# The up projection moved between pieces of the values, edge row turns and output matmuls

## The edit

`up` gets a gap on either side in more steps. In the first step of a group, half of the first value matmuls stands ahead of `up` and half behind it; in the second step one of the turns of the edges' second rows (`edge_transpose` 2) stands ahead and the other (3) behind; in the steps 29 to 38 two of the four matmuls of the first output tile stand ahead and two behind. In the third step of each group and in the last steps `rows_back` runs before `up` instead of behind it. No instruction of work is added or removed.

```diff
@@ -1059,7 +1059,7 @@
             def min_unit(u):
                 return min(u, UNITS - 1) if isinstance(u, int) else u
 
-            def step(q, par, scores=None, gaps={}):
+            def step(q, par, scores=None, back_first=True, gaps={}):
                 live = live_at(q, par)
                 gap = lambda name: gaps.get(name, nothing)()
                 run = lambda n, stage, *a: stage(*back(q, par, n), *a) if live(n) else None
@@ -1067,9 +1067,12 @@
                 gap("z")
                 run(3, transpose_xq)
                 gap("xqT")
+                if back_first:
+                    run(1, rows_back, live(4))
                 run(3, up)
                 gap("up")
-                run(1, rows_back, live(4))
+                if not back_first:
+                    run(1, rows_back, live(4))
                 run(1, ffn)
                 gap("f")
                 run(0, transpose_x, live(3))
@@ -1115,16 +1118,18 @@
                     last = T.matmul(SMZ[0:HP, 0:ROWS], headsel[:, m, :], prod[:, m, :], start=(m == 0), stop=(m == KC - 1))
                 last.then_inc(e_pe, 1)
 
-            def edge_v(g, r):
-                if isinstance(g, int) and g == 0 and r == 0:
+            def edge_v(g, r, m0, m1):
+                if isinstance(g, int) and g == 0 and r == 0 and m0 == 0:
                     pe.wait_ge(wv_in, 16)
-                pe.wait_ge(kq_s, 4 * g + 3 + r)
-                for mm in range(2):
+                if m0 == 0:
+                    pe.wait_ge(kq_s, 4 * g + 3 + r)
+                for mm in range(m0, m1):
                     m = 2 * r + mm
                     for k in range(KC):
                         last = T.matmul(EB[r][:, mm * ROWS:(mm + 1) * ROWS], wv_sb[:, k, m * P:(m + 1) * P],
                                         hT[:, 0, k, :], start=(k == 0), stop=(k == KC - 1))
-                last.then_inc(v_pe, 1)
+                if m1 == 2:
+                    last.then_inc(v_pe, 1)
 
             def edge_broadcast(g, m, last):
                 if m == 0:
@@ -1138,31 +1143,34 @@
                 T.matmul(EB[m % 2][:], headexp[:, m, :], ab[:].rearrange("h s r -> h (s r)"), start=True,
                          stop=True).then_inc(bc_pe, 1)
 
-            def edge_output(h, par, j):
+            def edge_output(h, par, j, c0, c1):
                 k = num(h, par)
-                if j == 0:
+                if j == 0 and c0 == 0:
                     pe.wait_ge(aC_s[par], 16 * h + 16)
-                at_least(pe, y_s, 2 * (k - 1) + 1 + j)
-                for c in range(KC):
+                if c0 == 0:
+                    at_least(pe, y_s, 2 * (k - 1) + 1 + j)
+                for c in range(c0, c1):
                     last = T.matmul(EB[j][:], aC[par][:, c, j * P:(j + 1) * P], wo_sb[:, c, :], start=(c == 0),
                                     stop=(c == KC - 1))
-                last.then_inc(o_pe, 1)
+                if c1 == KC:
+                    last.then_inc(o_pe, 1)
 
             def output_gaps(h, par):
-                return {"xqT": lambda: edge_output(h, par, 0), "xT": lambda: edge_output(h, par, 1)}
+                return {"xqT": lambda: edge_output(h, par, 0, 0, 2), "up": lambda: edge_output(h, par, 0, 2, KC),
+                        "xT": lambda: edge_output(h, par, 1, 0, KC)}
 
             def m_body(h, r, last=False):
                 i = 2 * h + r
                 now = lambda f, *a: nothing if last else lambda: f(i, *a)
                 before = lambda f, *a: lambda: f(i - 1, *a)
                 seq = lambda *fs: lambda: [f() for f in fs]
-                step(*m_step(h, r, 0), gaps={"xqT": before(edge_v, 0), "xT": before(edge_scores, *m_step(h, r, 0)),
-                                             "q2T": before(edge_v, 1)})
+                step(*m_step(h, r, 0), back_first=False, gaps={"xqT": before(edge_v, 0, 0, 1), "up": before(edge_v, 0, 1, 2), "xT": before(edge_scores, *m_step(h, r, 0)),
+                                             "q2T": before(edge_v, 1, 0, 2)})
                 if isinstance(i, int) and i == 1:
                     weights_done()
-                step(*m_step(h, r, 1), scores=i - 1, gaps={
+                step(*m_step(h, r, 1), scores=i - 1, back_first=False, gaps={
                     "z": seq(now(edge_transpose, 0), now(edge_transpose, 1)),
-                    "xqT": seq(now(edge_transpose, 2), now(edge_transpose, 3)),
+                    "xqT": now(edge_transpose, 2), "up": now(edge_transpose, 3),
                     "xT": now(edge_qk, 0, False), "q2T": now(edge_qk, 1, False),
                     "down": before(edge_broadcast, 0, last)})
                 step(*m_step(h, r, 2), scores=i - 1, gaps={
@@ -1189,11 +1197,11 @@
             for t in range(NSTEP0, NODE_UNITS - 1):
                 step(*divmod(t, 2))
             NH = NODE_UNITS // 2
-            step(NH - 1, 1, gaps=dict(output_gaps(0, 0), z=lambda: pe.wait_ge(wo_in, 16)))
+            step(NH - 1, 1, back_first=False, gaps=dict(output_gaps(0, 0), z=lambda: pe.wait_ge(wo_in, 16)))
             with pe.Fori(0, F_ITERS) as i:
                 for par in range(2):
-                    step(NH + i, par, gaps=output_gaps(i + par, 1 - par))
-            step(NH + F_ITERS, 0, gaps=output_gaps(F_ITERS, 1))
+                    step(NH + i, par, back_first=False, gaps=output_gaps(i + par, 1 - par))
+            step(NH + F_ITERS, 0, back_first=False, gaps=output_gaps(F_ITERS, 1))
             for t in range(UNITS - 1, UNITS + 3):
                 step(*divmod(t, 2))
```

## The program it belongs to

```python
x = x + gnn(layernorm(x), src, dst, ...)          # 10000 x 512, 2500 edges, dst sorted
x = x + bitlinear_ffn(layernorm(x))

def gnn(h, src, dst, ...):                        # h is layernorm(x)
    q, k, v = h @ Wq, h @ Wk, h @ Wv              # per head, 8 heads of 64
    attn = softmax of k[src] . q[dst] / 8 over the edges of one dst
    a = segment_sum(attn * v[src], dst)
    x = layernorm(h + a @ Wo)
    return layernorm(x + relu(x @ W1 + b1) @ W2 + b2)

def bitlinear_ffn(x):                             # x rounded to 8 bits per row, ternary weights
    h = round_clamp(relu(bitlinear(x, w_up)))     # 512 -> 32, the "up" projection
    return bitlinear(h, w_down)                   # 32 -> 512, "down"
```

## Where the time went without the edit

| | before |
|---|---|
| time, median of 3 | 718.71 us |
| profiled execution: its own time, its span | 723.63 us, 721.9 us |
| mean granted TensorE clock | 0.923 of full speed |
| PE (matmul) busy | 605.0 us, 84% |
| DVE (VectorE) busy | 587.2 us, 81% |
| POOL (GpSimd) busy | 507.8 us, 70% |
| ACT (ScalarE) busy | 471.5 us, 65% |
| chain that ended last | PE 48%, ACT 15%, issue 14%, POOL 10%, DVE 10% |

### One profiled run, no edit

How to read it: one execution, slowest core, us unless ns; L and a number is a source line. 1 busy time by engine, 2 the same in 40 slices (tenths; PEclk the granted TensorE clock), 3 DMA queues, 4 the chain that set the end, 5 groups by cost and what they waited for, 6 DMA issues and landing times.

```text
span 721.9 us, 12023 instructions
## 1 busy us (share of the span) xinstructions
PE 605.0 (84%) x3238; PEld 436.3 (60%) x3238; DVE 587.2 (81%) x1500; ACT 471.5 (65%) x1003; POOL 507.8 (70%) x605
## 2 busy tenths in 40 slices
PE   2599999999999899899889988996689998989620
PEld 1486776776767667667667766684445555555410
DVE  5645898887999987997988999869879888889761
ACT  0326586785876965956867868858456676676640
POOL 7256777787788877787787888676557767767531
PEclk9999998998999989989989999989579999999755
DMA  3722222132132332231221322153213333241101
GB/s 115 224 60 74 73 74 74 59 104 73 60 103 74 111 94 62 87 114 59 90 86 59 103 73 70 61 153 117 68 59 118 104 110 117 92 140 58 59 29 51
DMA packets 27047, 63.32 MB, mean 88 GB/s; under 512 B 6589, under 2 KB 11845, under 8 KB 26958
## 3 DMA queue, kind: packets, MB, share of 16 engines
q0 software_dynamic: 16640, 51.96, 22.8%
q1 hardware_dynamic: 10358, 10.84, 4.9%
HBM read 37.02 MB, written 21.01 MB: 80 GB/s over the span
## 4 chain that ended last, share of the span: by engine, by line
PE 48%; ACT 15%; issue 14%; POOL 10%; DVE 10%; DMA 0%; ACTq 0%; DVEq 0%; POOLq 0%
PE bank L1107 20%; PE bank L1147 9%; PE bank L1030 5%; PE bank L1012 4%; ACT sb L627 3%; POOL out_dram L865 3%; ACT sb L718 2%; ACT sb L635 2%; DVE sb L430 2%; ACT sb L723 2%; PE bank L1138 2%; PE bank L1039 2%; ACT sb L642 2%; POOL sb L856 2%; PE bank L1125 1%
## 5 line engine op out<-in xcount | busy, mean ns | idle before, releaser
L1107 PE MATMUL bank<-sb 128*128 128x256 f32 x640 | 156.9, 402 | 2.1 <-ACT sb L723 1.9
L1107 PEld LDWEIGHTS bank<-sb 128*128 128x128 f32 x640 | 126.6, 203 | 22.9 <-ACT sb L723 4.2
L856 POOL DMA_INDIRECT sb<-in_x_dram,sb x80 | 86.6, 1083 | 28.4 <-issue 28.0
L865 POOL DMA_INDIRECT out_dram<-sb x80 | 82.7, 1033 | 32.7 <-issue 28.3
L829 POOL TENSOR_TENSOR sb<-sb 128x1024 f32<-128x1024 f32 x40 | 94.5, 2362 | 6.9 <-DVE sb L376 6.8
L834 POOL TENSOR_TENSOR sb<-sb 128x6 f32<-128x6 f32 x41 | 57.2, 1395 | 48.7 <-DVE sb L402 48.4
L1030 PE MATMUL bank<-sb 128*96 128x256 f32 x320 | 83.8, 408 | 0.7 <-issue 0.7
L635 ACT ACTIVATE sb<-sb 128x512 int16<-128x512 f32 x80 | 60.6, 805 | 34.0 <-POOL sb L841 33.6
L665 ACT ACTIVATE sb<-bank,sb 128x256 f32<-128x256 f32 x160 | 76.5, 556 | 7.1 <-PE bank L1012 7.1
L430 DVE SCALAR_TENSOR_TENSOR sb<-bank,sb 128x512 f32<-128x512 f32 x80 | 56.0, 739 | 24.4 <-PE bank L1039 24.4
L1125 PE MATMUL bank<-sb 128*128 128x256 f32 x320 | 73.9, 384 | 0.0
(11 more groups left out here) (189 smaller groups left out, 1229.4 us busy)
## 6 DMA issues: line engine op xcount, KB each, us to landing
sb<-sb SPq DMA_DIRECT2D x10, 512.0 KB, 3.2
sb<-in_x_dram,sb POOLq DMA_INDIRECT x120, 3.6
out_dram<-sb POOLq DMA_INDIRECT x80, 2.9
sb<-in_L_gnn_Wk_dram SPq DMA_DIRECT2D x1, 1024.0 KB, 5.4
sb<-in_L_gnn_Wq_dram SPq DMA_DIRECT2D x1, 1024.0 KB, 5.3
sb<-in_L_gnn_Wv_dram SPq DMA_DIRECT2D x1, 1024.0 KB, 5.3
sb<-in_L_gnn_Wo_dram SPq DMA_DIRECT2D x1, 1024.0 KB, 6.1
sb<-in_dst_dram SPq DMA_DIRECT2D x1, 390.6 KB
```

The lines of the kernel that those rows point to most:

```text
L856: G.indirect_dma_start(xin[par][:, j, :], None, x[:, :], bass.IndirectOffsetOnAxis(ap=rows_i[:, 2 * u + j:2 * u + j + 1], axis=0)).then_in ...
L865: G.indirect_dma_start(out[:, :], bass.IndirectOffsetOnAxis(ap=sct_i[:, 2 * u + j:2 * u + j + 1], axis=0), res[par][:, j, :], None, bounds ...
L1107: last = T.matmul(EB[m % 2][:, side * ROWS:(side + 1) * ROWS], w[:, k, m * P:(m + 1) * P], hT[:, side, k, :], start=(k == 0), stop=(k == K ...
```

## A guess before measuring

The prediction took TensorE's instruction order to bound both long stages, with short waits on ScalarE and VectorE. It summed 718.7 - 5 (output) + 3 (second steps) - 1 (third steps) - 0.3 (drain) to 715.4 us, range 711.8 to 719.8.

## Timing with the edit

The kernel now needs 1.3% less time.

The kernel after took 708.22 us (median of 4 runs, 705.82 to 711.06); the kernel before took 718.46 us in the same comparison. The ratio is 0.9865, with a 95% interval of 0.9829 to 0.9901: faster by 9.7 us, 7.1 to 12.3 (the two medians lie 10.2 us apart).

A forecast was written before the change was run, and what follows sets the result against it.

The forecast's parts named there:

- Output steps: Ten steps with output matmuls: up and normalisation come earlier, the transpose_x wait goes; about 0.5 us a step, 5 us gained.
- Second steps of the edge groups: One turn moved behind up: TensorE idles about 0.5 us more, some 0.2 us returns; 0.3 us a group, 3 us lost.
- Third steps: rows_back moves into the 1.36 us eviction wait, but ffn waits for L436 anyway; 0.1 us a group, 1 us gained.
- First steps and drain: First steps: up earlier, but ScalarE and GpSimd pace the next up, nothing gained; drain, paced by VectorE: up to 0.3 us.

## Afterwards

### Why the prediction was right in direction and missed the range

The gain has two causes. The larger is the output tile split around up: ten steps went from 139.05 to 133.25 us, as TensorE no longer waits for ScalarE's normalisation ahead of `transpose_x`. Taking this split alone out of the change brought the ten steps back to 139.01 us and the kernel from 708.22 to 713.69 us. The other, some 4.5 us by the medians (718.21 to 713.69), is TensorE's clock in the steps of the edge groups: fewer stretches ran at a granted clock of 0.5, 20.5 us of them instead of 44.4 in the two traces, while groups at full clock got no shorter. The kernel with the output split alone (710.26 us), whose edge steps were unchanged, also had less time at half clock and came out 2 us shorter than its output steps explain, so the 4.5 us are uncertain by about as much.

- **Output steps, predicted 5 us gained.** The prediction said that up waits behind an output tile though its input is ready, and that a shorter way to up lets the normalisation come earlier and the 0.65 us wait at `transpose_x` go. That is what the trace after shows: up starts 0.06 us behind the eviction that feeds it, the wait is gone, and a step is 0.58 us shorter. Mechanism right, size 0.8 us short.
- **Second steps of the edge groups, predicted 3 us lost.** With one of the two turns moved behind up, TensorE was to idle half a microsecond longer ahead of it. The wait came (0.75 us ahead of up instead of 0.20), but a group of three steps at full clock takes 47.8 us before and 47.8 to 48.0 after, so at most 0.2 us a group is lost. With both turns ahead of up again and all else as after, the kernel took 709.64 us, no faster.
- **Third steps, predicted 1 us gained.** This is the step that failed: `rows_back` moves into the wait ahead of up, and "most of that second is only a longer ffn wait". As an account of order it held, since a wait of 0.37 us for VectorE's L436 appears and the full-clock group is no shorter. But the prediction priced a wait of TensorE only by what comes later for it, and put what the clock of the idle engine does next at nothing. For second and third steps together it had 2 us lost, where the edge part gained some 4.5 us. Before, the granted clock went to 0.5, the 1.2 GHz level, within 2 to 4 us of the start of that 1.2 to 1.4 us wait in six of eight third steps, and a group with one 6.8 us stretch took 50.1 to 51.3 us instead of 47.8. That this wait brings the clock down is shown by the kernel that only added work: `rows_back` run twice, once in the wait and once at its place, took 710.32 us against 718.08 us, its mean clock in the edge steps was 0.99 instead of 0.94, and no half-clock stretch began in a third step.
- **How much of the 4.5 us is `rows_back`.** The third steps alone, with `rows_back` ahead of up and nothing else changed, took 713.39 us against 718.08, a gain of 4.7 us, at a mean clock of 0.943 to 0.945 in six of eight executions (0.927 to 0.934 before). The whole change but for the output tile gained 4.5 us. So by the times, whose spread is some 2 us, `rows_back` brings the gain and the splits of the value tile and of the turns nothing that shows. The trace of the kernel with the third steps alone doesn't confirm it: it is of one of the two executions of 720 us, has 41.0 us at half clock, and a stretch begins in each of its eight third steps. Moving `rows_back` cuts the idle time of a third step into pieces of 0.2 to 0.7 us, at times up to 1.5 us at `ffn`, where running it twice takes most of it away.
- **First steps and drain, predicted 0 and 0.3 us gained.** First steps without a half-clock stretch take 14.6 to 15.2 us before and 14.3 to 15.3 after, but for one of 16.5. The last four steps took 0.7 us less (41.82 to 41.11 us); as they took 41.05 us with the output split alone, most of that isn't from `rows_back`.
- **The warning sign was in sight.** The rows of the third step that the prediction itself used show L1056 at 1.11 us, where the same two matmuls take 0.70 to 0.72 us elsewhere: the clock was already low there, and the prediction read the row for its wait alone. The mean clock of 0.923 stood in the table.

On the clock the page "TensorE: Matmul & The Clock Gate" of the Trainium skill says in its section on the HAM clock gate that "the default state is throttled, and activity releases the throttle", and in that on a second failure mode it tells of a kernel in which frequent micro-idles between groups of matmuls make the clock swing between its two levels. The traces agree: in an engine that is otherwise about 93% busy, a wait of 1.2 to 1.4 us was followed by a half-clock stretch in six of eight third steps. The same page of the Trainium skill, in its section Terms, puts the penalty at half of the time spent at half clock. Here it was 0.36 of it. A part of the slower work takes the place of waits for other engines: in the third step shown at half clock TensorE doesn't wait for VectorE's L524, and at full clock it waits 0.71 us.

What stays open: the splits of the value tile and of the turns, put in alone, gave executions of 716.94 to 723.28 us in four cases, about as before, and of 729.12 to 732.36 us at a mean clock of 0.907 to 0.909 in six. The low clock goes with those times, but why it fell isn't known, since no trace of such an execution exists. The waits ahead of up don't explain it by themselves: they were longest in this kernel (16.1 us from 60 to 460 us, 10.5 before, 7.6 after), yet they were measured in an execution with a mean clock of 0.936, above that of the kernel before. Nor is it known why some third steps with the same wait keep the full clock. The value tile's split was never run by itself, and neither was the doubled `rows_back` together with the output split.

### What to carry to other kernels

Look for an engine-order step that stands behind independent work though its input is ready, and for what hangs on it two links later; that part could be read from one step's timeline and was right to 0.8 us in 5.8. When TensorE paces a kernel, a wait of about a microsecond has a second price: count the time at half clock in the trace, see which waits come just ahead of it, and fill those first, with independent work or, as here, even with useless work. Work that is only moved opens a gap where it stood, so look at where the idle time goes. Compare whole periods of a repeating schedule, since a single step can lend time to its neighbour, and read the mean clock of every execution beside its time before two profiles are compared.

### What was unexpected of the hardware

TensorE's granted clock fell from full to half behind waits of only 1.2 to 1.4 us, for 6.8 us each time, in six of the eight third steps traced in the kernel before, in an engine otherwise about 93% busy. The same program got other amounts of them from one execution to the next: the kernel before ran with mean clocks from 0.923 to 0.934 and 715.4 to 724.2 us. 1.07 us of redundant transposes in each third step raised the mean clock to 0.953 to 0.955 and saved 7.8 us.
